# Graph attention over 50,000 edges: GpSimd's row scatters and row gathers taken one by one in turn instead of fourteen by fourteen

## The edit

GpSimd's program of the attention is written anew. Chunks 0 and 1 are gathered ahead of everything. After that, for each chunk c up to the 26th, GpSimd issues one scatter of chunk c and then one gather of chunk c + 2, fourteen times. Before the first of them it waits once until VectorE has written the indices of chunk c + 2, which VectorE does when it has last read the source rows of chunk c. The waits of the scatters stay. The last two chunks are scattered alone. The number of gathers and scatters, their sizes and the other engines' programs stay.

```diff
--- before.py
+++ after.py
@@ -874,29 +874,32 @@
     with nc.Block() as block:
         @block.gpsimd
         def _(pool):
-            def pick(c, b, turn):
-                wait_apart(pool, k.pool_past, ready, c + 1)
-                for j in range(EC):
-                    pool.indirect_dma_start(src_rows[b][:, j, :], None, by_src[:, :],
-                                            bass.IndirectOffsetOnAxis(src_at[b][:, j:j + 1], 0)).then_inc(picked[b], 16)
-
-            def put_rows(c, b):
+            def pick(b, j):
+                pool.indirect_dma_start(src_rows[b][:, j, :], None, by_src[:, :],
+                                        bass.IndirectOffsetOnAxis(src_at[b][:, j:j + 1], 0)).then_inc(picked[b], 16)
+
+            def chunk(c, b, ahead=True):
+
+                if ahead:
+                    wait_apart(pool, k.pool_past, ready, c + 3)
                 for j in range(EC):
                     if j % TG == 0:
                         wait_apart(pool, k.pool_past, rows_done, NT * c + j // TG + 1)
                     pool.indirect_dma_start(pairs[:, :], bass.IndirectOffsetOnAxis(put_at[b][:, j:j + 1], 0),
                                             out_rows[b][:, j, :], None, bounds_check=N - 1,
                                             oob_is_err=False).then_inc(put[b], 16)
-
-            pick(0, 0, 0)
+                    if ahead:
+                        pick(b, j)
+
+            for b in range(2):
+                wait_apart(pool, k.pool_past, ready, b + 1)
+                for j in range(EC):
+                    pick(b, j)
             with pool.Fori(0, ECHUNKS // 2 - 1) as t:
-                pick(2 * t + 1, 1, t)
-                put_rows(2 * t, 0)
-                pick(2 * t + 2, 0, t + 1)
-                put_rows(2 * t + 1, 1)
-            pick(ECHUNKS - 1, 1, ECHUNKS // 2 - 1)
-            put_rows(ECHUNKS - 2, 0)
-            put_rows(ECHUNKS - 1, 1)
+                chunk(2 * t, 0)
+                chunk(2 * t + 1, 1)
+            chunk(ECHUNKS - 2, 0, ahead=False)
+            chunk(ECHUNKS - 1, 1, ahead=False)
             for b in range(2):
                 wait_apart(pool, k.pool_past, put[b], PUTS * (ECHUNKS // 2))
 
```

## The program it belongs to

```python
edge_index = jnp.stack([src, dst])
h = jnp.maximum(_layernorm(x), 0.0)
# layer 1, on h:
xt = (x @ W.T + bias).reshape(n, H, C)               # 4 heads of 32
alpha = leaky_relu(sum(xt * a_src)[row] + sum(xt * a_dst)[col], 0.2)
ex = jnp.exp(alpha - segment_max(alpha, col)[col])
alpha = ex / (segment_sum(ex, col)[col] + 1e-16)
out = segment_sum(xt[row] * alpha[..., None], col)   # x = x + out
# layer 2, on relu(layernorm(x)):
h = relu(xc @ W1[:d] + xn @ W1[d:] + b1)             # xc = x[row], xn = x[col]
mask = sigmoid(h @ W2 + b2)
w = mask / (segment_sum(mask, row)[row] + 1e-09)
agg = segment_sum(w[:, None] * xn, row)
out_emb = where(deg > 0, 0.5 * x + 0.5 * agg, x)
x = x + relu(out_emb @ Wl + bl)
```

## Where the time went without the edit

| | before |
|---|---|
| time, median of 3 runs | 3258.1 us (3253.19 to 3259.97) |
| the profiled execution | 3261.86 us, span 3260.1 us |
| GpSimd (POOL) busy | 2187.0 us, 67% of the span |
| VectorE (DVE) busy | 1989.1 us, 61% |
| TensorE (PE) busy | 1300.5 us, 40% |
| ScalarE (ACT) busy | 1191.6 us, 37% |
| gathers of the attention, `at_src<-by_src`, 392 | 373.5 us, 953 ns of one, first start 601.6 us, last 1601.7 us |
| scatters of the attention, `node_pairs<-at_out`, 392 | 413.0 us, 1054 ns of one, first start 651.0 us, last 1651.8 us |
| idle time of GpSimd ahead of them | 157.5 us and 145.5 us, of these "issue" 109.1 and 118.8 |
| the gathers of the messages, `me_prod<-node_pairs`, 392 | 388.7 us, 992 ns of one |

### Profiler output for the unedited kernel

How to read it: one execution, slowest core, us unless ns; L and a number is a source line. 1 busy time by engine, 2 the same in 40 slices (tenths; PEclk the granted TensorE clock), 3 DMA queues, 4 the chain that set the end, 5 groups by cost and what they waited for, 6 DMA issues and landing times. The chain is left out here.

```text
span 3260.1 us, 35764 instructions
## 1 busy us (share of the span) xinstructions
PE 1300.5 (40%) x8254; PEld 1185.4 (36%) x8254; DVE 1989.1 (61%) x5877; ACT 1191.6 (37%) x2702; POOL 2187.0 (67%) x1974
## 2 busy tenths in 40 slices
PE   0888788311221112211125343333433434320776
PEld 0788778311121112211114333233332333320555
DVE  3667776577767777777746454444544445430999
ACT  1777777333333333333312212122121221211887
POOL 3767776377777777777646888888888888874000
PEclk9888888655556555655556665666666666655999
DMA  2687888543344434443322333333334444433996
GB/s 75 249 295 296 303 309 305 184 137 127 127 137 138 140 127 135 128 149 126 110 76 53 61 62 63 60 62 62 61 62 68 80 82 77 82 41 70 294 324 204
DMA packets 332371, 451.70 MB, mean 139 GB/s; under 512 B 43004, under 2 KB 272054, under 8 KB 327316
## 3 DMA queue, kind: packets, MB, share of 16 engines
q1 hardware_dynamic: 219220, 313.43, 27.9%
q0 software_dynamic: 113088, 137.57, 21.8%
HBM read 209.39 MB, written 261.01 MB: 144 GB/s over the span
## 5 line engine op out<-in xcount | busy, mean ns | idle before, releaser
L1374 POOL DMA_INDIRECT sums<-me_out,me_to x392 | 635.1, 1620 | 153.4 <-issue 115.0
L887 POOL DMA_INDIRECT node_pairs<-at_out,put_at x392 | 413.0, 1054 | 145.5 <-issue 118.8
L880 POOL DMA_INDIRECT at_src<-by_src,src_at x392 | 373.5, 953 | 157.5 <-issue 109.1
L1367 POOL DMA_INDIRECT me_prod<-node_pairs,me_at x392 | 388.7, 992 | 128.3 <-issue 118.8
L622 POOL DMA_INDIRECT dst_rows<-in_x_dram,in_dst_at x392 | 370.3, 945 | 154.3 <-issue 112.7
L1086 PE MATMUL at_ps_t<-ident,at_h 128*128 128x128 f32 x392 | 102.5, 406 | 831.8 <-ACT at_h L1067 739.3
L1086 PEld LDWEIGHTS at_ps_t<-ident,at_h 128*128 128x128 f32 x392 | 72.2, 212 | 847.8 <-ACT at_h L1067 847.4
L1578 PE MATMUL me_ps_q<-w_dst,me_turned 128*128 128x128 f32 x784 | 142.1, 345 | 378.4 <-DVE me_prod L1497 378.4
L1439 DVE SCALAR_TENSOR_TENSOR me_same<-me_ps_r,me_keys,upto 128x128 f32<-128x128 f32 x392 | 115.4, 348 | 272.3 <-PE me_ps_r L1556 272.2
L1578 PEld LDWEIGHTS me_ps_q<-w_dst,me_turned 128*128 128x128 f32 x784 | 130.7, 255 | 388.6 <-issue 385.1
L1589 PE MATMUL me_ps_v<-me_msg,me_same 128*128 128x130 f32 x784 | 173.8, 354 | 202.9 <-DVE me_msg L1510 202.9
(11 more groups left out here) (259 smaller groups left out, 4604.9 us busy)
## 6 DMA issues: line engine op xcount, KB each, us to landing
node_pairs<-pair_rows SPq DMA_DIRECT2D x39, 1300.0 KB
at_dst<-by_dst SPq DMA_DIRECT2D x28, 924.0 KB, 6.6
by_src<-src_rows SPq DMA_DIRECT2D x39, 660.0 KB
by_dst<-dst_rows SPq DMA_DIRECT2D x39, 660.0 KB
sums<-zeros SPq DMA_DIRECT2D x28, 910.0 KB, 4.5
no_total<-sums SPq DMA_DIRECT2D x39, 650.0 KB, 7.0
h_rev<-at_h SPq DMA_DIRECT2D x28, 896.0 KB, 3.8
me_h<-h_rev SPq DMA_DIRECT2D x196, 128.0 KB, 2.1
```

Of the source, the lines that this page charges most:

```text
L880: pool.indirect_dma_start(src_rows[b][:, j, :], None, by_src[:, :], bass.IndirectOffsetOnAxis(src_at[b][:, j:j + 1], 0)).then_inc(picked[b ...
L887: pool.indirect_dma_start(pairs[:, :], bass.IndirectOffsetOnAxis(put_at[b][:, j:j + 1], 0), out_rows[b][:, j, :], None, bounds_check=N - 1 ...
L1367: pool.indirect_dma_start(prod[b][:, j, :], None, halves[:, :], bass.IndirectOffsetOnAxis(at_in[b][:, j:j + 1], 0)).then_inc(picked[b], 16)
L1374: pool.indirect_dma_start(sums[:, :], bass.IndirectOffsetOnAxis(at_out[b][:, i:i + 1], 0), out[b][:, i, :], None, compute_op=ALU.add).then ...
```

## Timing with the edit

Change in run time: +0.6%.

The change made the kernel slower: 3276.22 us median of 5 runs (3272.11 to 3279.49) against 3255.95 us (3253.19 to 3259.97, 5 runs), ratio 1.006, 95% interval [1.0045, 1.0075], about +20 us. In the traces the attention, from the start of its first gather to the end of its last scatter, grew from 1051.1 us (601.63 to 1652.73) to 1071.0 us (595.62 to 1666.63), by 19.9 us. The two profiled spans differ by only 10.9 us (3271.0 and 3260.1), because in the one of after the attention happened to begin 6.0 us earlier and what follows it took 3.0 us less; the change touches neither part.

What follows compares the result with a forecast made beforehand. GpSimd's indirect DMAs were taken to bound the attention. Switching costs of +33 us less about 3 gave +30, with +13 or +40 as alternatives; +22 us was taken, giving 3280 us, range 3261 to 3300.

Steps and rivals of the forecast that it cites:

- GpSimd is the bound of the stage: Attention: GpSimd's 28 back-to-back indirect DMAs take about 36.6 us a chunk; VectorE needs 33.7 us, then waits for gathers.
- Waits for nobody: GpSimd in the attention: it never waits for another engine there, so all of the +22 us lies on the path.
- Nothing is removed: Attention: the new order saves no work, start and end keep their waits; only the price of one instruction moves.
- The price of a pair: GpSimd's attention DMAs: 364 scatter-gather pairs at 0.05 + 0.04 us, +33 us, less about 3 us for existing switches.
- +30 us in full: Attention: every alternating pair pays its whole switching cost, +33 us less about 3 us for switches already there.
- +13 if half is paid: Attention: only half the switching cost is paid if it needs a longer run of the other kind before it, +13 us.
- +22 taken: Attention: the slowdown the prediction settled on, +22 us, all of it on the path.
- the price could need a longer row of the other kind: Attention: a switch might cost extra only behind a longer run of the other DMA kind; then +13 us.
- a gather could rise to the 1.02 us seen in the messages: Attention gathers: 1.02 us each, as in the messages, where kinds change every two instructions; then +40 us.
- The strongest way to the other side: Attention: the once-a-chunk long scatter (28 x 0.99 = 28 us) vanishes, switches cost nothing: 3230 us; faster by over 0.2% given 0.08.

## Review

### Why the change cost time, and why the prediction of a slower kernel held

The forecast was 3280 us (+22), in a range of 3261 to 3300; measured were 3276.22 us (+20.3). The main cause of the measured outcome is the time that GpSimd is busy with one indirect DMA: next to one of the other direction a scatter takes 1.02 instead of 0.98 us and a gather 0.98 instead of 0.94 us, and the new order puts 364 scatters and 364 gathers there. The two groups together grew by 20.0 us, the attention by 19.9 us. With the new program kept and only the order set back to fourteen and fourteen, the kernel took 3256.43 us, ratio 0.9992 [0.9982, 1.0001] to the kernel before.

- **GpSimd is the bound of the stage, so each added microsecond counts in full.** Right. VectorE needs 33.8 us for a chunk and then waits for the gathers, 78.7 us in sum before and 98.1 us after; once the gathers have begun, GpSimd stands still for VectorE only near the two ends of the stage (26.7 us in both kernels). "Waits for nobody" was not quite so: once a chunk an indirect DMA that runs beside one addition of VectorE takes 0.9 us longer in the mean, which the profile shows as a longer instruction and not as a wait.
- **Nothing is removed.** Right. The order needs the same 784 instructions with the same gap of 0.30 us, and the waits at both ends stayed.
- **The price of a pair: 0.05 us for the gather and 0.04 us for the scatter, +30 us in full, +13 if half is paid, +22 taken.** The amount held, its parts did so less well. The scatter's part came as read from the trace of before (1.02 us). The gather's part was read too high: 0.99 us is what the first gather takes behind a row of scatters, and behind a single scatter it takes 0.977 in the mean. Means over the traces to the nanosecond, the long ones left out, are 0.944 us for a gather and 0.985 us for a scatter deep in a long row, and 1.023 us for a scatter behind a single gather. So a pair costs (0.977 - 0.944) + (1.023 - 0.985) = 0.071 us more, x 364 = 25.9 us. The 27 rounds of scatters and gathers that were there already paid about 0.13 us each for both instructions behind each switch, 3.5 us, which falls away: +22.4 us. The sum for the full price (+30) was too high by the gather's part, and the sum for half of it (+13) described something that doesn't happen; the +22 that were taken between the two were near the truth partly by luck.
- **That the price could need a longer row of the other kind.** Wrong: one instruction of the other direction suffices, for a scatter in full and for a gather for 0.033 of 0.046 us. What was overlooked is that the price also lasts for two instructions. With two and two in turn, half as many switches, the kernel took 3276.99 us, +18.5 us; its first and second gathers took 0.99 and 0.97 us.
- **That a gather could rise to the 1.02 us seen in the messages (+40).** It didn't. There the gathers stand behind two accumulating scatters. Behind two plain ones, in the kernel with two and two in turn, a gather takes 0.99 us, so it isn't the change every two instructions that makes 1.02; why the messages' gathers cost more was not tried.
- **The strongest way to the other side: the long DMA, 28 x 0.99 us, vanishes and the time falls to 3230 us.** It didn't happen, as the long one has nothing to do with fourteen scatters in a row. It is the indirect DMA, scatter or gather, that GpSimd starts while VectorE adds `at_dst` to `mixed_rows` (2.02 us, once a chunk), and it ends 0.8 to 0.9 us after that addition, 28 of 28 times in each of the two traces. The order of GpSimd's instructions leaves the addition where it is. This is read off the traces; no run took the addition away. In before the long ones cost 26.6 us in sum over what their places cost otherwise, in after 24.1 us, so 2.5 us were gained here; 22.4 - 2.5 = 19.9 us, which is what the attention grew by.
- **A rival that the prediction didn't name: reads and writes in flight together as the cause.** With the scatters cut to 4 floats of 260, one by one still took 18.4 us more than fourteen by fourteen, stage against stage (3279.51 and 3256.66 us in all). And in the kernel before the first scatter took 1.03 us after 13.4 us in which GpSimd issued nothing, with its gathers over, while a scatter behind a scatter took 0.98 us after 13.3 us of the same idleness. The price is one of GpSimd's own work on the instruction and not of the data under way.

That GpSimd's row in the profile is the making of descriptors, and not the moving of data, can be read here: a scatter of 4 floats takes the same 0.98 us as one of 260, and both land more than 2 us after their issue. The Trainium skill, Perfetto Trace Analysis, section on the timeline of a software-made DMA ("DMA Instruction — SWDGE (GPSIMD)"), says so outright: the end that the profiler reports is that of the last GpSimd core finishing its descriptors. The trace agrees.

### What to carry to other kernels

Where GpSimd issues indirect DMAs back to back and sets the pace, keep gathers together and scatters together; interleaving them finely costs 0.03 to 0.04 us an instruction here, and going from one and one to two and two gives next to nothing back, because the price lasts for two instructions. A long instruction that looks like a stall of GpSimd's own is worth laying beside the other engines' timeline: here it went with one VectorE instruction and not with the order of the DMAs. Before paying for a finer order, look whether anyone waits for what comes earlier by it: here VectorE needed all fourteen gathers of a chunk, and they were complete after the same 28 instructions in either order. Read the price off the places where the trace already switches, look at the second and third instruction behind the switch as well as the first, and compare with the median of a long row.

### What was not expected of the hardware

- The price of a change of direction outlives 13.4 us of idle time (1.03 us, then 1.00, then 0.98), and idle time alone has no price (0.98 us behind 13.3 us between two scatters).
- It is spread over two instructions: gathers 0.99, 0.97, 0.94 us, scatters 1.02, 1.00, 0.98 us.
- One indirect DMA of each chunk takes 0.6 us or more longer (in the mean 0.9 us), with full rows and with rows of 4 floats alike (2.05 us): the one that GpSimd starts while VectorE does the 2.02 us addition of `mixed_rows` and `at_dst`. It ends 0.8 to 0.9 us after the addition, so the closer it starts behind the addition's start, the longer it takes; the longest, a gather of 2.82 us, started 0.06 us behind it. VectorE's other long instructions do no such thing (3.2 us ahead of this one, 4.1 us for a scan). What sets this addition apart was not tried.
- A scatter of 128 rows takes GpSimd 0.98 us with 16 bytes a row and with 1040 bytes a row.
